# Half of the first edge stage's message product on GpSimd

## The chip, the cores and the metric

The kernel runs on one core of a Trainium2 chip. The metric is the time of one execution on the device, in microseconds (us). Three executions of the kernel before were timed; a fourth was profiled. TensorE multiplies matrices, VectorE, ScalarE and GpSimd work on tensors, and SyncE issues the transfers (DMA) between the chip's main memory and the on-chip buffer, SBUF.

## The reference

The reference is a graph network of two layers over 3125 nodes with 256 features and 50,000 edges, sorted by destination. Each layer adds attention over the edges and a token mixer, and then a feed-forward part with experts. What the change touches is the first layer's attention over the edges:

```python
h_src = h[src]
h_dst = h[dst]
alpha = jnp.einsum('ehd,hd->eh', h_src, a_src) + jnp.einsum('ehd,hd->eh', h_dst, a_dst)
enc = jax.nn.relu(edge_attr @ edge_W.T + edge_b).reshape(-1, H, D)
alpha = alpha + jnp.sum(enc * h_dst, axis=-1)
alpha = jnp.where(alpha >= 0, alpha, 0.2 * alpha)
amax = jax.ops.segment_max(alpha, dst, num_segments=n)
ex = jnp.exp(alpha - amax[dst])
...
out = jax.ops.segment_sum(h_src * attn[..., None], dst, num_segments=n)
```

There are 8 heads of 32 features (H and D here; `H` and `DH` in the kernel). The product of a source row's features with its head's weight is the message.

## The kernel before, in words

The kernel is a row of stages (norm, table, mixer, first edge stage, combine, experts, a second layer of the like), separated by barriers of all engines. `edges` is one function for both edge stages; `encoded` is true in the first. The 50,000 edges are padded to 51,200: 50 groups (`NG`) of 8 tiles (`GT`) of 128 edges, with an edge in each partition. A row of the source table holds 8 heads of 33 columns (32 features and a score) and 8 more scores: 264 columns for the message (`MSG`), 272 in all.

Every engine has its own program and walks over the 50 groups by the helper `groups` (the first and the last written out, the rest in a loop of two groups). All buffers that the stage reads or writes are double (`Gs`, `Gd`, `msg`, `O`, `same`, ...), and `b` is the group's half. Semaphores alone set the order.

For group n, VectorE does the score addition (line 645), four products of the encoder with the destination rows (line 649) with four reductions (line 691), the addition and the leaky maximum that give `alpha` (lines 658, 665), `same_dst`, a comparison that says which edges share a destination (line 629), two scans and a maximum over the sorted edges (lines 671 to 676), the borders of the next group (lines 637, 640), and the subtraction of the maximum (line 680). ScalarE then takes the exponential and writes it into the 33rd column of `msg` (line 601, semaphore `s_exp`). VectorE waits for that and multiplies the source features with it for all 8 tiles in one instruction (line 687, `s_msg`). `msg_step` is the number of tiles of one such instruction, `msgs` how many there are a group: 8 and 1 in the first stage, 2 and 4 in the second.

TensorE transposes `alpha` (line 560) and the maxima (line 566), makes the encoder of group n+1 (line 545), and only then sums the messages of group n-1 by destination (line 554, eight tiles, 16 matmul records). So the sums of a group start about a step after its messages are made. `same_dst` of group n waits until the sums of group n-2 are done, since it writes the buffer that they read. ScalarE moves the encoder's results (line 586) and the sums (line 595) from TensorE's memory to SBUF.

SyncE issues all transfers of the stage from one queue, in this order for group n: the chunk of group n+2 (`load_chunk`, lines 482 to 486) when this half of the destination buffers is used; then, after a wait for the messages of group n (line 83, through `gate`), the source and destination rows of group n+2 (`load_rows`, line 490); then the save of group n-1 (line 503). The wait is needed since the message reads the buffer `Gs` that the load overwrites. GpSimd has no work in the first edge stage; in the second it issues the gathers of the destination rows (line 533).

Of the kernel before, what the change touches and what calls it, by code (L numbers as in the profile page):

```python
# [11 lines left out]
ALU = mybir.AluOpType  # L12
# [15 lines left out]
EP = P  # L28
# [51 lines left out]
def gate(eng, sem, value, passed):  # L80

    eng.wait_ge(sem, value)
    eng.sem_inc(passed, 1)
# [330 lines left out]
def edges(nc, io, g, layer, src_rows, dst_from, sums_out, attr_parts):  # L414
# [6 lines left out]
    with Phase(nc, f"edges{layer}") as ph:  # L421
# [53 lines left out]

        loads, row_loads = (3, 2) if encoded else (2, 1)
        s_dst = g["got1"][1]
        msg_step = GT if encoded else 2
        msgs = GT // msg_step

        def load_chunk(sp, n, b):
            sp.dma_start(dstb[b][:, :, :].rearrange("p c e -> p (c e)"),
# [5 lines left out]
        def load_rows(sp, n, b):  # L488
            for to, rows in ((Gs[b], src_rows), (Gd[b], dst_from))[0:row_loads]:
                sp.dma_start(to[:, :, :], rows[bass.ds(n * GE, GE), :].rearrange("(c e) w -> e c w", e=EP)).then_inc(s_rows[b], 16)  # L490

        @block.sync
        def _(sp):
            for b in range(2):
                sp.sem_inc(s_saved[b], 16)
                load_chunk(sp, b, b)
                load_rows(sp, b, b)

            def save(n, b):

                gate(sp, s_out, n * GT + (SLOTS_O + GT), s_passed)
                gate(sp, s_max, n + 3, s_passed)
                sp.dma_start(sums_out[bass.ds(n * GE, GE), :].rearrange("(c e) w -> e c w", e=EP),
                             O[b][:, :, :]).then_inc(s_saved[b], 16)

            def group(n, k, b, before, after):
                gate(sp, s_used[b], 2 * (k + 1), s_passed)
                if encoded:
                    gate(sp, s_enc, n * (GT // 2) + (2 + GT // 2), s_passed)
                load_chunk(sp, n + 2, b)  # L510

                gate(sp, s_msg, n * msgs + msgs, s_passed)
                load_rows(sp, n + 2, b)
                if before:
                    save(n - 1, 1 - b)

            groups(sp, group)
            save(NG - 1, 1)
            for b in range(2):
                sp.wait_ge(s_chunk[b], 16 * loads * (NG // 2 + 1))  # L520
                sp.wait_ge(s_rows[b], 16 * row_loads * (NG // 2 + 1))
                sp.wait_ge(s_saved[b], 16 * (NG // 2 + 1))

        if not encoded:
            @block.gpsimd
            def _(pool):
                for n in range(NG):
                    if n >= 2:

                        gate(pool, s_chain, n - 1, s_passed)  # L530
                    for c in range(GT):
                        at = n * GT + c
                        pool.indirect_dma_start(Gd[n % 2][:, c, :], None, dst_from,  # L533
                                                bass.IndirectOffsetOnAxis(ap=g["dst1"][:, at:at + 1], axis=0)
                                                ).then_inc(s_dst[n % 2], 16)

        @block.tensor
        def _(pe):
            def encode(n, k, b):
                pe.wait_ge(s_chunk[b], 16 * loads * (k + 1))  # L540
                for q in range(GT // 2):

                    pe.wait_ge(s_enc, n * (GT // 2) + (q + 1))
                    for c in range(2):
                        mm = pe.matmul(p_e[0:EP, q % 2, c, :], attr[b][:, (2 * q + c) * EP:(2 * q + c + 1) * EP],
                                       enc_w[:, :], start=True, stop=True)
                    mm.then_inc(s_penc, 1)

            def sums(n, b):
                for c in range(GT):  # L550
                    if c % msg_step == 0:
                        pe.wait_ge(s_msg, n * msgs + (c // msg_step + 1))
                    pe.wait_ge(s_out, n * GT + (c + 1))
                    pe.matmul(p_o[0:EP, c % SLOTS_O, 0:MSG], same[b][:, c, :], msg[b][:, c, :],  # L554
                              start=True, stop=True).then_inc(s_sum, 1)

            def group(n, k, b, before, after):

                gate(pe, s_alpha, n + 1, s_passed)
                pe.transpose(p_t[0:GT * H, 0:EP], alpha[:, :, :].rearrange("p c h -> p (c h)"),  # L560
                             g["ident"][0:EP, 0:EP]).then_inc(s_aT, 1)
                gate(pe, s_top, n + 2, s_passed)

                gate(pe, s_mcopy, n + 1, s_passed)
                gate(pe, s_below, n + 1, s_passed)
                pe.transpose(p_m[0:EP, 0:GT * H], top[:, :], g["ident"][0:GT * H, 0:GT * H]).then_inc(s_mT, 1)  # L566
                if encoded and after:
                    encode(n + 1, k + b, 1 - b)
                if before:
                    sums(n - 1, 1 - b)  # L570


            pe.sem_inc(s_sum, 2 * GT)
            if encoded:
                encode(0, 0, 0)
            groups(pe, group)
            sums(NG - 1, 1)
# [46 lines left out]
        def _(v):  # L624
# [17 lines left out]
            def group(n, k, b, before, after):  # L642
                v.wait_ge(s_rows[b], 16 * row_loads * (k + 1))
                if encoded:
                    v.tensor_tensor(alpha0[:, :, :], score(b), Gd[b][:, :, MSG:ROW], ALU.add).then_inc(s_chain, 1)
                    for q in range(GT // 2):
                        v.wait_ge(s_enc, n * (GT // 2) + (q + 3))
                        e4 = enc[:, q, :, :].rearrange("p c (h w) -> p c h w", w=DH)
                        v.tensor_tensor(e4, e4, Gd[b][:, 2 * q:2 * q + 2, 0:MSG].rearrange("p c (h w) -> p c h w", w=HW)[:, :, :, 0:DH],
                                        ALU.mult).then_inc(s_prod, 1)  # L650
                        if q:
                            v.wait_ge(s_prod, n * (GT // 2) + q)
                            dots(q - 1)
                    v.wait_ge(s_prod, n * (GT // 2) + GT // 2)
                    dots(GT // 2 - 1)
                    v.wait_ge(s_encfree, n * (GT // 2) + GT)
                    v.wait_ge(s_chain, n * 2 + 1)
                    v.tensor_tensor(alpha0[:, :, :], alpha0[:, :, :], dot[:, :, :], ALU.add).then_inc(s_chain, 1)
                    v.wait_ge(s_chain, n * 2 + 2)
                else:  # L660
                    v.wait_ge(s_dst[b], 16 * GT * (k + 1))
                    v.tensor_tensor(alpha0[:, :, :], score(b), Gd[b][:, :, :], ALU.add).then_inc(s_chain, 1)
                    v.wait_ge(s_chain, n + 1)
                v.wait_ge(s_below, n + 1)
                v.scalar_tensor_tensor(alpha[:, :, :], alpha0[:, :, :], NEG_SLOPE, alpha0[:, :, :],
                                       ALU.mult, ALU.max).then_inc(s_alpha, 1)
                same_dst(n, k, b)

                v.wait_ge(s_aT, n + 1)
                v.wait_ge(s_pen, n + 2)  # L670
                v.tensor_tensor_scan(fwd[:, :], pen[:, 0:EP], p_t[0:GT * H, 0:EP], -BIG,
                                     ALU.add, ALU.max).then_inc(s_scan, 1)
                v.tensor_tensor_scan(bwd[:, ::-1], pen[:, 1:EP + 1][:, ::-1], p_t[0:GT * H, 0:EP][:, ::-1], -BIG,
                                     ALU.add, ALU.max).then_inc(s_scan, 1)
                v.wait_ge(s_scan, n * 2 + 2)
                v.tensor_tensor(top[:, :], fwd[:, :], bwd[:, :], ALU.max).then_inc(s_top, 1)  # L676
                if after:
                    borders(n + 1, k + b, 1 - b)
                v.wait_ge(s_mT, n + 1)
                v.tensor_tensor(below[:, :, :], alpha[:, :, :], p_m[0:EP, 0:GT * H].rearrange("p (c h) -> p c h", h=H),  # L680
                                ALU.subtract).then_inc(s_below, 1)
                v.wait_ge(s_exp, n + 1)

                for q in range(msgs):
                    part = slice(msg_step * q, msg_step * (q + 1))
                    to = msg[b][:, part, :].rearrange("p c (h w) -> p c h w", w=HW)
                    v.tensor_tensor(to[:, :, :, 0:DH], Gs[b][:, part, 0:MSG].rearrange("p c (h w) -> p c h w", w=HW)[:, :, :, 0:DH],  # L687
                                    to[:, :, :, DH:HW].to_broadcast([EP, msg_step, H, DH]), ALU.mult).then_inc(s_msg, 1)

            def dots(q):  # L690
                v.tensor_reduce(dot[:, 2 * q:2 * q + 2, :], enc[:, q, :, :].rearrange("p c (h w) -> p c h w", w=DH),
# [2241 lines left out]
```

## Time and profile before

| what | us |
|---|---|
| median of three executions | 4902.58 |
| lowest and highest | 4897.33 and 4902.94 |
| profiled execution | 4895.04 |
| its span from the first to the last instruction | 4893.3 |
| first edge stage, from the first to the last score addition | 1479.78 to 2050.30 |

One execution was recorded by the hardware profiler. The times in its rows count from the span's start. Busy times leave out waiting, so an engine that is busy 91% of a stretch can still set its length if its work is a chain with short waits in between.

### The profile page before, as it was taken

Reading aid. Unit: us, or ns where it says so; the run is one execution under the profiler, and the core shown is the slowest. Engines: PE = TensorE matmul, PEld = TensorE weight load, DVE = VectorE, ACT = ScalarE, POOL = GpSimd, SP = SyncE. Lnnn points to the kernel's source line nnn. Section 1 sums busy time; section 2 is a strip of 40 time slices with the busy share of each in tenths; the row PEclk is TensorE's granted clock in tenths of the full one; section 3 lists DMA queues with packets and bytes.
Section 4 is the critical chain, followed back from the end, with each engine's and each line's share of the span. In section 5 each row is a group of like instructions: output and inputs, shape, how many; then the busy total and the mean of one; then the engine's idle time right before and its main releaser. Section 6 shows DMA issues by size and latency. Waiting matters only on the chain. (4 is left out here: it accounts for less than half of the span.)

```text
span 4893.3 us, 57172 instructions
## 1 busy us (share of the span) xinstructions
PE 3683.4 (75%) x16622; PEld 2719.7 (56%) x16622; DVE 2441.7 (50%) x5321; ACT 1631.0 (33%) x3919; POOL 1851.9 (38%) x1842
## 2 busy tenths in 40 slices
PE   3759899898995676642799699668855555479998
PEld 3548677687773444421799577433334343347776
DVE  5743643645418999774000301687845555543333
ACT  2324344344334444401344233103213333023333
POOL 0047777777730000023111001777757777300000
PEclk8979999999996777766899899899967777689999
DMA  6036776767689999911799645666678888410000
GB/s 191 10 87 210 232 226 223 229 212 227 219 149 309 342 340 342 333 43 45 296 345 345 226 140 158 206 210 208 220 177 254 267 252 259 99 61 0 0 0 26
DMA packets 665012, 944.31 MB, mean 193 GB/s; under 512 B 81741, under 2 KB 595922, under 8 KB 657322
## 3 DMA queue, kind: packets, MB, share of 16 engines
q1 hardware_dynamic: 575330, 734.83, 46.0%
q0 software_dynamic: 80992, 196.78, 15.1%
q10 hardware_dynamic: 8496, 10.24, 0.6%
q8 instruction: 106, 1.74, 0.1%
q14 instruction: 88, 0.72, 0.0%
HBM read 597.90 MB, written 345.05 MB: 193 GB/s over the span
## 5 line engine op out<-in xcount | busy, mean ns | idle before, releaser
L554 PE MATMUL edges_ps_p_o<-edges_msg,edges_same 128*128 128x264 f32 x1600 | 568.5, 530 | 0.1
L554 PEld LDWEIGHTS edges_ps_p_o<-edges_msg,edges_same 128*128 128x128 f32 x1600 | 425.3, 273 | 127.6 <-issue 19.4
L1003 POOL DMA_INDIRECT mix_gathered<-table,idx_dst x416 | 419.7, 1009 | 141.8 <-issue 126.1
L533 POOL DMA_INDIRECT edges_rows_dst<-dtable,idx_dst x400 | 415.8, 1040 | 143.8 <-issue 125.7
L1003 POOL DMA_INDIRECT mix_gathered<-table,idx_src x416 | 417.2, 1003 | 134.3 <-issue 126.4
L595 ACT ACTIVATE edges_out<-edges_ps_p_o 128x264 f32<-128x264 f32 x800 | 311.8, 390 | 214.9 <-PE edges_ps_p_o L554 195.9
L1127 PE MATMUL mix_ps_d<-mix_w,mix_hid 128*128 128x256 f32 x1600 | 362.8, 380 | 0.0
L1110 PE MATMUL mix_ps_u<-HT_m,mix_w 128*128 128x384 f32 (+1 forms) x1280 | 354.0, 435 | 0.0
L1127 PEld LDWEIGHTS mix_ps_d<-mix_w,mix_hid 128*128 128x128 f32 x1600 | 297.9, 191 | 37.0
L2655 ACT ACTIVATE experts_h<-experts_ps_p,experts_bias,experts_scale 128x256 f32<-128x256 f32 (+1 forms) x320 | 197.4, 617 | 318.2 <-PE experts_ps_p L2607 230.4
L1110 PEld LDWEIGHTS mix_ps_u<-HT_m,mix_w 128*128 128x128 f32 x1280 | 246.0, 192 | 98.3
L747 POOL MEMSET combine_tab<- 128x6600 f32 x2 | 11.2, 5598 | 681.1 <-POOLq L76 681.1
L2685 DVE SCALAR_TENSOR_TENSOR X<-experts_ps_py,gates,X 128x256 f32 x200 | 96.7, 483 | 344.7 <-PE experts_ps_py L2630 344.4
L687 DVE TENSOR_TENSOR edges_msg<-edges_rows_src,edges_msg 128x512 f32<-128x512 f32 (+1 forms) x250 | 241.8, 1017 | 41.0 <-ACT edges_msg L601 41.0
L119 POOL DMA_INDIRECT tqueries_gathered<-table,tqueries_gather_at x224 | 212.4, 948 | 86.4 <-issue 68.5
L1455 DVE TENSOR_TENSOR XN<-XN,mix_ps_d 128x256 f32<-128x256 f32 x100 | 42.1, 421 | 360.2 <-PE mix_ps_d L1127 360.2
L1935 PE MATMUL moe_ps_u<-moe_xt,moe_w 128*128 128x128 f32 x1792 | 211.8, 277 | 8.8 <-ACT moe_xt L1964 8.8
L1935 PEld LDWEIGHTS moe_ps_u<-moe_xt,moe_w 128*128 128x128 f32 x1792 | 211.3, 194 | 12.2 <-DMA moe_w<-in_moe_blob 8.1
L394 PE MATMUL table_ps_ph<-table_wt,HT_g 128*128 128x272 f32 x900 | 214.0, 401 | 4.9 <-DVE table_wt L352 4.9
L1986 DVE TENSOR_TENSOR moe_y<-moe_ps_d,moe_w 128x256 f32<-128x256 f32 x56 | 23.8, 425 | 387.8 <-PE moe_ps_d L1944 387.8
L1269 ACT ACTIVATE mix_hid<-mix_ps_u,mix_b 128x256 f32<-128x256 f32 (+1 forms) x320 | 163.8, 526 | 155.0 <-PE mix_ps_u L1110 154.5
L566 PE MATMUL edges_ps_p_m<-ident,edges_top 64*128 64x64 f32 x100 | 29.5, 295 | 235.3 <-DVE edges_top L676 235.3
(389 smaller groups left out, 7357.3 us busy)
## 6 DMA issues: line engine op xcount, KB each, us to landing
moe_w<-in_moe_blob SPq DMA_DIRECT2D x56, 2182.0 KB, 10.1
edges_rows_src<-src_rows SPq DMA_DIRECT2D x104, 1088.0 KB, 6.1
sums<-edges_out SPq DMA_DIRECT2D x100, 1088.0 KB, 7.0
src_rows<-mix_gathered SPq DMA_DIRECT2D x52, 1088.0 KB, 5.2
dst_rows<-mix_gathered SPq DMA_DIRECT2D x52, 1088.0 KB, 5.2
edges_rows_dst<-dst_rows SPq DMA_DIRECT2D x52, 1088.0 KB, 8.8
edges_dstb<-in_dst_row SPq DMA_DIRECT2D x104, 512.0 KB, 6.1
table<-table_rows SPq DMA_DIRECT2D x45, 680.0 KB, 3.4
```

Of the source, the lines that this page charges most:

```text
L119: pool.indirect_dma_start(got_rows[n % 2][:, c, :], None, table, bass.IndirectOffsetOnAxis(ap=at[:, n * GT + c:n * GT + c + 1], axis=0)).t ...
L394: mm = pe.matmul(ph_[:, t % SLOTS, 0:ROW], turned[:, a, t * P:(t + 1) * P], wt[:, r % 2, a, :], start=(a == 0), stop=(a == HALF - 1))
L533: pool.indirect_dma_start(Gd[n % 2][:, c, :], None, dst_from, bass.IndirectOffsetOnAxis(ap=g["dst1"][:, at:at + 1], axis=0)).then_inc(s_ds ...
L554: pe.matmul(p_o[0:EP, c % SLOTS_O, 0:MSG], same[b][:, c, :], msg[b][:, c, :], start=True, stop=True).then_inc(s_sum, 1)
L595: act.activation(O[b][:, c, 0:MSG], p_o[0:EP, c % SLOTS_O, 0:MSG], ACT.Copy).then_inc(s_out, 1)
L687: v.tensor_tensor(to[:, :, :, 0:DH], Gs[b][:, part, 0:MSG].rearrange("p c (h w) -> p c h w", w=HW)[:, :, :, 0:DH], to[:, :, :, DH:HW].to_b ...
L1003: pool.indirect_dma_start(got_rows[side][n % 2][:, c, :], None, table, bass.IndirectOffsetOnAxis(ap=g[name][:, at:at + 1], axis=0)).then_i ...
L1110: mm = pe.matmul(pu[:, n % 4, 0:tiles[part] * P], w1[:, i, f * P:(f + 1) * P], turned[:, i, at], start=(i == 0), stop=(i == HALF - 1))
L1127: mm = pe.matmul(pd[:, bank, 0:D], hid[part][:, f, (j - first[part]) * P:(j - first[part] + 1) * P], w2[:, f, :], start=(f == 0), stop=(f ...
L1269: act.activation(hid[part][:, f, :], pu[:, n % 4, 0:tiles[part] * P], ACT.Gelu, bias=b1[:, f:f + 1]).then_inc(s["hid"], 1)
L1935: mm = pe.matmul(p_u[:, s % 2 * 2 + f // 4, f % 4 * P:(f % 4 + 1) * P], w1(s, i, f), xt[s % 2][:, i, :], start=(i == 0), stop=(i == HALF - 1))
L2655: act.activation(hid[:, m % 2, f, 0:width[part]], p_[:, f, 0:width[part]], ACT.Relu, bias=bias[:, layer, e * HALF + f:e * HALF + f + 1], s ...
```

## The change

In the first edge stage VectorE makes the message of a group's first four tiles only, and GpSimd that of the other four, by the same instruction on the same kind of views. The function `message` is called by both. GpSimd walks over the groups with `groups`, waits for the exponential and counts a new semaphore, `s_half`. Two waits for it are added: on SyncE behind the wait for VectorE's messages and ahead of the row loads, and on TensorE ahead of the fifth tile of the sums. In the second edge stage the instructions are those of before.

```diff
-        msg_step = GT if encoded else 2
-        msgs = GT // msg_step
+        msg_step = GT // 2 if encoded else 2
+        msgs = 1 if encoded else GT // msg_step
+        s_half = ph.sem("half")
...
                 gate(sp, s_msg, n * msgs + msgs, s_passed)
+                if encoded:
+                    gate(sp, s_half, n + 1, s_passed)
                 load_rows(sp, n + 2, b)
...
-        if not encoded:
+        def message(eng, b, c0):
+
+            part = slice(c0, c0 + msg_step)
+            to = msg[b][:, part, :].rearrange("p c (h w) -> p c h w", w=HW)
+            return eng.tensor_tensor(to[:, :, :, 0:DH], Gs[b][:, part, 0:MSG].rearrange("p c (h w) -> p c h w", w=HW)[:, :, :, 0:DH],
+                                     to[:, :, :, DH:HW].to_broadcast([EP, msg_step, H, DH]), ALU.mult)
+
+        if encoded:
+            @block.gpsimd
+            def _(pool):
+                def group(n, k, b, before, after):
+                    pool.wait_ge(s_exp, n + 1)
+                    message(pool, b, msg_step).then_inc(s_half, 1)
+
+                groups(pool, group)
+        else:
             @block.gpsimd
...
             def sums(n, b):
                 for c in range(GT):
-                    if c % msg_step == 0:
+                    if encoded and c == msg_step:
+                        pe.wait_ge(s_half, n + 1)
+                    elif c % msg_step == 0:
                         pe.wait_ge(s_msg, n * msgs + (c // msg_step + 1))
...
                 for q in range(msgs):
-                    part = slice(msg_step * q, msg_step * (q + 1))
-                    to = msg[b][:, part, :].rearrange("p c (h w) -> p c h w", w=HW)
-                    v.tensor_tensor(to[:, :, :, 0:DH], Gs[b][:, part, 0:MSG].rearrange("p c (h w) -> p c h w", w=HW)[:, :, :, 0:DH],
-                                    to[:, :, :, DH:HW].to_broadcast([EP, msg_step, H, DH]), ALU.mult).then_inc(s_msg, 1)
+                    message(v, b, msg_step * q).then_inc(s_msg, 1)
```

## Rows read from the trace of the kernel before

**Rows 1.** Stretches, us: busy us (instructions) by engine, granted clock, DMA share, GB/s.
```profile
1600.00:1700.00 100.00, 68.38 (x222) 44.09 (x220) 90.50 (x166) 48.47 (x129) 0.00 (x0) 0.75 1.09 344
...
1900.00:2000.00 100.00, 70.86 (x222) 45.91 (x220) 90.78 (x165) 48.57 (x127) 0.00 (x0) 0.73 1.07 338
```

**Rows 2.** One group in time: start, us, engine, line, operation [idle before, releaser].
```profile
1757.55 2.29 DVE L687 TENSOR_TENSOR edges_msg<-edges_rows_src,edges_msg 128x2048 f32<-128x2048 f32 x1 [0.38 <-ACT edges_msg L601]
...
1759.76 0.26 DVE L645 TENSOR_TENSOR edges_alpha<-edges_rows_src,edges_rows_dst 128x64 f32<-128x64 f32 x1
...
1760.10 0.39 SPq L490 DMA_DIRECT2D edges_rows_src<-src_rows  x1
...
1760.59 0.53 SPq L490 DMA_DIRECT2D edges_rows_dst<-dst_rows  x1
1761.13 0.68 DVE L691 TENSOR_REDUCE edges_dot<-edges_enc 128x16 f32<-128x512 f32 x1
...
1763.52 1.28 DVE L691 TENSOR_REDUCE edges_dot<-edges_enc 128x16 f32<-128x512 f32 x2
...
1768.68 0.32 ACT L601 ACTIVATE edges_msg<-edges_below 128x64 f32<-128x64 f32 x1 [3.32 <-DVE edges_below L680]
...
1771.24 0.26 DVE L645 TENSOR_TENSOR edges_alpha<-edges_rows_src,edges_rows_dst 128x64 f32<-128x64 f32 x1
```

**Rows 3.** Groups by form, first edge stage: count | busy us, mean ns | idle before.
```profile
L554 PE MATMUL edges_ps_p_o<-edges_msg,edges_same 128*128 128x264 f32 x800 | 291.0, 540 | 0.0
...
L687 DVE TENSOR_TENSOR edges_msg<-edges_rows_src,edges_msg 128x2048 f32<-128x2048 f32 x50 | 114.6, 2292 | 20.4 <-ACT edges_msg L601 20.4
...
L629 DVE TENSOR_TENSOR edges_same<-edges_dstb,idx_dst 128x1024 f32<-128x1024 int32 x50 | 61.3, 1225 | 8.3 <-PE edges_ps_p_o L554 5.0 <-issue 0.3
```

**Rows 4.** The first and the last of the 50 score additions, in time.
```profile
1479.78 0.26 DVE L645 TENSOR_TENSOR edges_alpha<-edges_rows_src,edges_rows_dst 128x64 f32<-128x64 f32 x1 [8.03 <-DMA edges_rows_dst<-dst_rows]
...
2050.30 0.26 DVE L645 TENSOR_TENSOR edges_alpha<-edges_rows_src,edges_rows_dst 128x64 f32<-128x64 f32 x1
```

**Rows 5.** VectorE's waits in the stage: total us, times, longest us.
```profile
DVE edges_same L629 <- PE edges_ps_p_o L554: 5.0, 10, 0.7
```

**Rows 6.** Sums, same_dst and the next sums in order of time.
```profile
1515.10 6.62 PE L554 MATMUL edges_ps_p_o<-edges_msg,edges_same 128*128 128x264 f32 x16
...
1521.86 1.23 DVE L629 TENSOR_TENSOR edges_same<-edges_dstb,idx_dst 128x1024 f32<-128x1024 int32 x1 [0.39 <-PE edges_ps_p_o L554]
...
1527.07 5.77 PE L554 MATMUL edges_ps_p_o<-edges_msg,edges_same 128*128 128x264 f32 x16
```

**Rows 7.** DMA: an issue's count, size, us to landing; then stretches as above.
```profile
edges_rows_dst<-dst_rows SPq DMA_DIRECT2D x52, 1088.0 KB, 8.8
...
1754.00:1760.00 6.00, 3.16 (x11) 1.59 (x12) 5.22 (x10) 2.79 (x8) 0.00 (x0) 0.69 1.13 358
1761.00:1762.50 1.50, 1.50 (x5) 1.11 (x4) 1.50 (x4) 0.69 (x2) 0.00 (x0) 0.50 0.83 217
```

**Rows 8.** Second edge stage: the stretch, and line 687 (ns min/median/max, starts).
```profile
3617.00:4190.00 573.00, 303.50 (x900) 222.49 (x900) 294.30 (x651) 182.26 (x551) 415.85 (x400) 0.74 0.83 251
...
L687 DVE TENSOR_TENSOR edges_msg<-edges_rows_src,edges_msg x200: 677/687/765, 3636.7 to 4179.7; 128x512 f32<-128x512 f32 x100
```

**Rows 9.** GpSimd's groups by form: two copies of one input.
```profile
L112 POOL COPY tqueries_gather_at<-idx_src 128x224 int32<-128x224 int32 x1 | 0.4, 367 | 7.9 <-POOLq L76 7.9
...
L112 POOL COPY tproj_gather_at<-idx_src 128x72 int32<-128x72 int32 x1 | 0.2, 240 | 268.9 <-POOLq L76 268.9
```

**Rows 10.** A copy on GpSimd beside VectorE's pairs, in order of time.
```profile
3135.45 0.28 POOL L112 COPY tkeys_gather_at<-idx_src 128x120 int32<-128x120 int32 x1 [8.55 <-POOLq L76]
3135.47 0.73 DVE L2163 TENSOR_TENSOR tkeys_ext<-XN,fac 128x256 f32<-128x256 f32 x2 [26.97 <-PEq L76]
...
3141.50 0.61 DVE L2163 TENSOR_TENSOR tkeys_ext<-XN,fac 128x256 f32<-128x256 f32 x2
...
3147.39 0.66 DVE L2163 TENSOR_TENSOR tkeys_ext<-XN,fac 128x256 f32<-128x256 f32 x2
```

## What the change will do: the prediction

> **What bounds the kernel now.** The kernel is a row of stages, one after another, so a change to one stage is worth what it does to that stage's length. The first edge stage is read in four steps. First the stretches [rows 1]: in four stretches of 100 us, of which the first and the last are shown, VectorE is busy some 91%, TensorE 68 to 71%, ScalarE under 50%, GpSimd not at all, and the DMA engines carry 338 to 344 GB/s. Then one group in order of time [rows 2]: the score addition (line 645) starts at 1759.76 and that of the next group at 1771.24, 11.48 us later. Between the two VectorE runs one instruction after another, and the group's only message product (line 687) comes last, 0.03 us after ScalarE's exponential. Third the forms [rows 3]: the product of 128x2048 takes 2.292 us, 50 times. Fourth the stage's length [rows 4]: from the first score addition at 1479.78 to the last at 2050.30 are 49 steps, 570.5 us, a mean of 11.64.
>
> So VectorE's chain sets the step, but two others are close. TensorE: `same_dst` waits for the sums of two groups before, ten times, 5.0 us in all [rows 5]. Its loop goes sums, `same_dst`, scans, transposition, encoding, sums. In [rows 6] the sums run 1515.10 to 1521.72, `same_dst` starts 0.14 later, and the next sums start 5.21 after that. The loop is the sums' own time plus 5.35, and the sums take 5.77 or 6.62 there, on a mean 291.0/50 = 5.82 [rows 3]: 11.17 for the loop. DMA: it reaches 358 GB/s where it never pauses, and falls to 217 for about 1.5 us just after the row loads are issued [rows 7]. At 358 throughout, the step's bytes (341 GB/s over 11.64 us) would need 11.1 us.
>
> **The change, part by part.** VectorE's product goes from 128x2048 to 128x1024. The nearest rows are 1.225 us for a 128x1024 product form (line 629) and 2.292 for the old one [rows 3]: 2.292 - 1.225 = 1.07 us less on the chain, 50 times, if nothing holds it up. VectorE's bare step would be 11.48 - 1.07 = 10.41.
>
> GpSimd gains 50 products of 128x1024 with two inputs in SBUF. Before has no such row. Its copies of one input take 240 ns for 72 elements and 367 for 224 [rows 9]: 0.836 ns an element over a fixed 0.18. With both operands read side by side the half takes 0.18 + 0.86 = 1.03 us; one after the other, 0.18 + 1.71 = 1.89. I take the second, since a product that needs two streams is nearer to two copies. The Trainium skill, page "GPSIMD Engine Reference", section "Elementwise — side-by-side cycle accounting", gives 4497 ns for a two-input addition of 2048 elements, which as an estimate makes about 2.25 us of a half.
>
> Who waits for GpSimd? TensorE's sums reach tile 4 one step later, so they lose nothing except in the last group (at most 1 us, once). On GpSimd itself nothing is queued behind the wait for the exponential but the next group. On SyncE the new gate stands before the row loads; behind it are those two loads, the save and the next group's chunk. Today the loads are issued 0.34 us after the score addition starts, and the later one, issued at 1760.59, lands 8.8 us later, about 1769.4, some 1.9 before its use [rows 2, 7]. A buffer is loaded again after two groups, so the test is over two steps: 9.24 us from score addition to the end of the exponential (1759.76 to 1769.00), then about 3.3 until GpSimd's half ends if it runs behind VectorE's, then 0.34 + 0.49 + 8.8 until the rows are there: 22.2, or 11.1 a step. That is hidden as long as the step is longer. The gate's own instructions are hidden by the same slack.
>
> Now the term that decides: does VectorE run at its own pace beside a GpSimd instruction that reads SBUF? Both halves are released by the same exponential, and behind VectorE's half come the score addition and two encoder products, all with two SBUF inputs. One place in the trace shows such an overlap [rows 10]: GpSimd copies 120 elements from 3135.45 while VectorE starts a two-input pair at 3135.47. That pair takes 0.73 us; the next two pairs of the same form, without the copy, take 0.61 and 0.66. The loss is 0.07 to 0.12 us, about the 0.10 us (120 x 0.836 ns) in which the copy reads. Per element read it is 0.6 to 1.0 ns; for the 2048 elements of GpSimd's half, 1.2 to 2.05 us. Against this stands the second edge stage, where GpSimd issues gathers for 415.85 of 573 us beside the same line 687 [rows 8], and the product keeps its 687 ns (765 at most): issuing gathers costs VectorE next to nothing. The loss is thus bounded by 0 and 2.05 us a group. A loss below nothing is excluded, since GpSimd's half takes no other work off VectorE. I take the upper end, 2.05: the new instruction reads tensors as the copy does and not as the gathers do, it reads a broken pattern (32 of 33 columns, and an operand that repeats) where the copy's was flat, and the copy started 0.02 us ahead of VectorE, so that some of its reading may have lain before the overlap.
>
> The Trainium skill speaks against the change here: page "SBUF — State Buffer", section "Who interferes with whom", says that a VectorE instruction with two SBUF inputs contends with a GpSimd instruction that reads SBUF, that the lock is exclusive, and that the loser waits for the whole instruction. The one overlap in this trace agrees in size (0.07 to 0.12 us lost beside 0.10 of reading); with the page's 2.25 us for the half the sum below would be some 10 us higher, 4953.
>
> Sum: the step becomes 11.48 - 1.07 + 2.05 = 12.46 us. TensorE's loop, even with sums of 6.62 (11.97), and the loads (11.1) then lie below it. Against the mean of 11.64 that is +0.82 a step, 49 times: +40 us. The profiled execution took 4895.04 us for a span of 4893.3, so it would take 4935; the median of the runs, 4902.58, is 7.5 higher, and the forecast is made for it: 4943.
>
> **The rivals.** *No contention.* GpSimd reads beside VectorE without loss, as its gathers do. The chain falls to 10.41, and the next bound is TensorE's loop (11.17) or DMA (11.1). The gain is at most 0.47 a step, 23 us; if the dip in the DMA rate stays (1.5 us at 217 instead of 358, worth 0.6), the step is 11.7 and nothing is gained. In between, -15 us: 4888. It decides as soon as VectorE loses less than about 0.8 us a group, since 10.41 + 0.8 reaches the other two bounds. For it speaks [rows 8], against it [rows 10].
>
> *Light contention.* VectorE loses the lower end, 1.2 us: its step is 11.6, and TensorE's waits stay as they are. Between -5 and +8 us: 4903, no change to be seen.
>
> *GpSimd is starved instead.* VectorE always goes first, and GpSimd advances only in the one-input reductions (line 691). The first lies 1.37 us behind the score addition and the last pair 3.76 behind [rows 2]; 1.71 us of reading then end about 4.3 us behind the score addition, and the gate on SyncE holds the row loads until 4.5. Two steps are 9.24 + 1.2 + 4.5 + 0.34 + 0.49 + 8.8 = 24.6, so 12.3 a step, +0.65: about +31 us, 4934. VectorE would then wait for rows, which it does only once before the change.
>
> *Longer blocking.* GpSimd's half takes 2.4 us and a hand-over of 0.2 comes on top: 11.48 - 1.07 + 2.6 = 13.0, +67 us: 4970.
>
> **How the numbers follow.** Forecast (VectorE loses about 2 us a group) 0.50, its own range 4920 to 4965; starved GpSimd 0.12; longer blocking 0.05; light contention 0.13; no contention 0.20. A difference under 0.2%, about 10 us, can't be told from no change here. Faster by more than that 0.20, within it 0.13, slower 0.67. The range reaches from 4884, inside the no-contention case, to 4972, past the longer blocking; about 0.15 is left out, most of it below.
>
> **What would show it.** In the profile of the changed kernel: VectorE's line for the message with 128x1024 at 1.2 us, and GpSimd's at 1.9 to 2.3. The loss would show as longer records, or as a gap of some 2 us, at VectorE's message, at the score addition or at the first encoder products, right where GpSimd's half runs; the score additions would stand 12.4 us apart; `same_dst` would not wait for TensorE any more, and the DMA rate of the stage would fall to about 320 GB/s. Row loads issued about 3.7 us after the exponential instead of 2.6 belong to it. If the score additions stand 11.2 apart with `same_dst` waiting for TensorE in most groups, the no-contention case holds. If VectorE waits for the rows' DMA, the starved case does. The prediction is wrong if VectorE's two-input records beside GpSimd's half keep the durations of before.

## The result and the profile after

The kernel with the change takes 4934.07 us (median of five executions), the kernel before 4902.58. The ratio is 1.0072, with a 95% interval of 1.0057 to 1.0087: slower by 28 to 43 us, 31.5 by the medians. The forecast was 4943, slower by 40.

One group of the changed kernel in order of time. GpSimd (POOL) now stands beside VectorE (DVE); line 531 is `message`, called by both engines, 665 the score addition, 669 the encoder products. These are the rows that answer to [rows 2].

```profile
1752.64 0.31 ACT L621 ACTIVATE edges_msg<-edges_below 128x64 f32<-128x64 f32 x1 [3.52 <-DVE edges_below L700]
...
1752.99 1.23 DVE L531 TENSOR_TENSOR edges_msg<-edges_rows_src,edges_msg 128x1024 f32<-128x1024 f32 x1 [0.38 <-ACT edges_msg L621]
1753.03 2.99 POOL L531 TENSOR_TENSOR edges_msg<-edges_rows_src,edges_msg 128x1024 f32<-128x1024 f32 x1 [9.20 <-ACT edges_msg L621]
...
1754.13 1.97 DVE L665 TENSOR_TENSOR edges_alpha<-edges_rows_src,edges_rows_dst 128x64 f32<-128x64 f32 x1
...
1756.03 1.28 DVE L669 TENSOR_TENSOR edges_enc<-edges_enc,edges_rows_dst 128x512 f32<-128x512 f32 x2
1756.28 0.39 SPq L491 DMA_DIRECT2D edges_rows_src<-src_rows  x1
...
1766.37 1.97 DVE L665 TENSOR_TENSOR edges_alpha<-edges_rows_src,edges_rows_dst 128x64 f32<-128x64 f32 x1
```

VectorE's half takes 1.23 us, as a product of that size should. GpSimd is released 0.04 us after VectorE and its record lasts until 1756.02. The score addition, 0.26 us before the change, now starts at 1754.13 and ends at 1756.10, just behind GpSimd's end. So the saved microsecond is there, and the next instruction of VectorE spends 1.7 us standing still. It is not shown as idle time: the wait is inside the instruction's record. Nothing in the program asks for that wait. The score addition has a semaphore for its rows alone, and it reads the other half of the double buffers, not the one that GpSimd works on.

The groups of the stage by form, as [rows 3], and then the score addition by itself (ns min, median, max, first and last start), as [rows 4]:

```profile
L531 POOL TENSOR_TENSOR edges_msg<-edges_rows_src,edges_msg 128x1024 f32<-128x1024 f32 x50 | 149.4, 2988 | 502.7 <-ACT edges_msg L621 502.7
...
L665 DVE TENSOR_TENSOR edges_alpha<-edges_rows_src,edges_rows_dst 128x64 f32<-128x64 f32 x50 | 96.9, 1938 | 6.1 <-DMA edges_rows_dst<-dst_rows 6.1
L531 DVE TENSOR_TENSOR edges_msg<-edges_rows_src,edges_msg 128x1024 f32<-128x1024 f32 x50 | 61.3, 1225 | 20.4 <-ACT edges_msg L621 20.4
```
```profile
L665 DVE TENSOR_TENSOR edges_alpha<-edges_rows_src,edges_rows_dst x50: 259/1972/1974, 1474.2 to 2071.0; 128x64 f32<-128x64 f32 x50
```

The line of the message fell from 2.292 to 1.225 us, -1.07. The line of the score addition rose from 0.254 to 1.972 (medians), +1.72. Together +0.65 us a group. The 49 steps take 596.8 us instead of 570.5, a mean of 12.18 instead of 11.64.

Two stretches of the stage, as [rows 1], and VectorE's waits, as [rows 5]:

```profile
1600.00:1700.00 100.00, 69.31 (x216) 44.89 (x215) 92.18 (x157) 47.11 (x123) 23.90 (x8) 0.72 1.03 326
...
1900.00:2000.00 100.00, 69.25 (x216) 44.34 (x215) 92.22 (x155) 47.76 (x125) 26.15 (x9) 0.72 1.02 327
```
```profile
DVE edges_msg L531 <- ACT edges_msg L621: 18.3, 48, 0.4
DVE edges_below L700 <- PE edges_ps_p_m L586: 3.9, 21, 0.2
DVE edges_same L649 <- issue: 0.3, 1, 0.3
```

VectorE still reads as 92% busy, though 1.7 of each 12.2 us is standing still; the busy share alone would have hidden the loss. `same_dst` no longer waits for TensorE, and the DMA rate fell from 341 to 326 GB/s: both are slack that the longer step opened.

### The profile page after: what moved, and what is told of

It reads as the page before. It is cut to its first block and busy times, and to the rows that moved or that the text cites. A ratio compares the mean times of both kernels' runs of the same rounds, so it can differ in the third digit from the quotient of the medians.

```text
span 4932.3 us, 57375 instructions
## 1 busy us (share of the span) xinstructions
PE 3686.8 (75%) x16622; PEld 2714.0 (55%) x16622; DVE 2473.5 (50%) x5321; ACT 1633.9 (33%) x3919; POOL 2010.9 (41%) x1892
## 5 line engine op out<-in xcount | busy, mean ns | idle before, releaser
L531 POOL TENSOR_TENSOR edges_msg<-edges_rows_src,edges_msg 128x1024 f32<-128x1024 f32 x50 | 149.4, 2988 | 502.7 <-ACT edges_msg L621 502.7
L580 PE MATMUL edges_ps_p_t<-ident,edges_alpha 128*64 128x128 f32 x100 | 30.5, 305 | 254.1 <-DVE edges_alpha L685 254.1
L1952 PEld LDWEIGHTS moe_ps_u<-moe_xt,moe_w 128*128 128x128 f32 x1792 | 210.9, 194 | 12.2 <-DMA moe_w<-in_moe_blob 8.1
L531 DVE TENSOR_TENSOR edges_msg<-edges_rows_src,edges_msg 128x512 f32<-128x512 f32 (+1 forms) x250 | 188.5, 804 | 41.0 <-ACT edges_msg L621 41.0
```

The lines of the kernel that those rows point to most:

```text
L531: return eng.tensor_tensor(to[:, :, :, 0:DH], Gs[b][:, part, 0:MSG].rearrange("p c (h w) -> p c h w", w=HW)[:, :, :, 0:DH], to[:, :, :, DH ...
L1952: mm = pe.matmul(p_u[:, s % 2 * 2 + f // 4, f % 4 * P:(f % 4 + 1) * P], w1(s, i, f), xt[s % 2][:, i, :], start=(i == 0), stop=(i == HALF - 1))
```

## The experiments

The theory (A): a GpSimd instruction that reads SBUF and a VectorE instruction with two inputs from SBUF run one after the other, and VectorE loses GpSimd's reading time. The rivals: GpSimd's half is simply 3 us long (B), the loss is a fixed price of a hand-over (C), any reading by VectorE is slowed (D), any access by GpSimd holds it (E), only two-input instructions of GpSimd do (F), late rows remain (G).

**GpSimd's half first, VectorE's after it**

```diff
                 v.wait_ge(s_exp, n + 1)

+                if encoded:
+                    v.wait_ge(s_half, n + 1)
                 for q in range(msgs):
                     message(v, b, msg_step * q).then_inc(s_msg, 1)
```

> GpSimd makes its half of the message first, and VectorE starts its half only when GpSimd is done, so that nothing of VectorE runs beside it. Theory A (the two engines' instructions that read two tensors of SBUF run one after the other, and GpSimd's half by itself takes 1.9 us): GpSimd's record falls from 2.99 to about 1.9 us, the score addition is back at 0.25 us, the step is 11.48 - 1.07 + 1.9 + 0.2 for the hand-over = 12.5 us, about +42 us on the kernel before: 4945. Rival B (GpSimd's half takes 3.0 us by itself, because of its broken pattern, and VectorE is merely slowed while it runs): the record stays at 3.0, the step is about 13.6 us, 5000.

Measured: 4944.52 us, ratio 1.0086 (1.0068 to 1.0105). The order of time:

```profile
1764.51 1.95 POOL L531 TENSOR_TENSOR edges_msg<-edges_rows_src,edges_msg 128x1024 f32<-128x1024 f32 x1 [10.46 <-ACT edges_msg L621]
1766.56 1.23 DVE L531 TENSOR_TENSOR edges_msg<-edges_rows_src,edges_msg 128x1024 f32<-128x1024 f32 x1 [2.48 <-POOL edges_msg L531]
1767.70 0.25 DVE L665 TENSOR_TENSOR edges_alpha<-edges_rows_src,edges_rows_dst 128x64 f32<-128x64 f32 x1
```

GpSimd's half by itself takes 1.95 us, not 2.99: 1.04 us of its record in the changed kernel is waiting for VectorE's half. The score addition is back at 0.25. Rival B falls. With the two halves forced into a row the kernel is only some 10 us slower by the medians, 0.38 us a step in the profiles, than with the halves "side by side": little of the 1.95 us had run in parallel.

**Two tiles instead of four on GpSimd**

```diff
-        msg_step = GT // 2 if encoded else 2
+        msg_step = GT - 2 if encoded else 2
...
-            part = slice(c0, c0 + msg_step)
+            part = slice(c0, min(c0 + msg_step, GT))
...
-                                     to[:, :, :, DH:HW].to_broadcast([EP, msg_step, H, DH]), ALU.mult)
+                                     to[:, :, :, DH:HW].to_broadcast([EP, part.stop - c0, H, DH]), ALU.mult)
```

> GpSimd makes two tiles of the message, VectorE six. Theory A, with a loss of 0.836 ns per element that GpSimd reads (2 x 512): VectorE saves 0.53 us and loses 0.86, the score addition takes about 1.1 us, the step is 11.48 + 0.33 = 11.8 us, about +15 us on the kernel before: 4918. Rival C (the loss is a fixed price of handing over between the engines, 1.7 us whatever the size): the score addition stays at 1.97 us, the step is 12.66, 4952.

Measured: 4917.44 us, ratio 1.0032 (1.0020 to 1.0044). One group:

```profile
1755.91 1.76 DVE L531 TENSOR_TENSOR edges_msg<-edges_rows_src,edges_msg 128x1536 f32<-128x1536 f32 x1 [0.38 <-ACT edges_msg L621]
1755.95 2.64 POOL L531 TENSOR_TENSOR edges_msg<-edges_rows_src,edges_msg 128x512 f32<-128x512 f32 x1 [9.47 <-ACT edges_msg L621]
1757.58 1.09 DVE L665 TENSOR_TENSOR edges_alpha<-edges_rows_src,edges_rows_dst 128x64 f32<-128x64 f32 x1
```

The score addition takes 1.09 us, 0.83 more than before: half of the 1.72 of four tiles. The loss goes with what GpSimd reads, and rival C falls. A tile moved to GpSimd saves VectorE 0.27 us and costs it 0.42.

**One input instead of two**

```diff
-                def group(n, k, b, before, after):
+                for n in range(NG):
                     pool.wait_ge(s_exp, n + 1)
-                    message(pool, b, msg_step).then_inc(s_half, 1)
-
-                groups(pool, group)
+                    pool.tensor_copy(msg[n % 2][:, msg_step:GT, :].rearrange("p c (h w) -> p c h w", w=HW)[:, :, :, 0:DH],
+                                     Gs[n % 2][:, msg_step:GT, 0:MSG].rearrange("p c (h w) -> p c h w", w=HW)[:, :, :, 0:DH]).then_inc(s_half, 1)
```

The copy writes the elements that the product writes, and reads its source features; the 50 groups are written out here instead of looped over.

> GpSimd's half is not multiplied: GpSimd copies its 128x1024 source elements into the message, with one input instead of two, so that the output has half of the messages without their weights. Theory A with a price of 0.836 ns per element read: GpSimd waits for VectorE's half and then reads for 0.86 us, its record is about 2.1 us, the score addition takes 0.25 + 0.86 = 1.1 us, VectorE's chain is 11.3 and the step 11.3 to 11.5: 4885 to 4896. Rival F (only an instruction with two inputs takes the lock): the score addition stays at 0.25 us. Rival C (a fixed price of 1.7 us): 1.97 us, 4934.

Measured: 4891.70 us, ratio 0.9978 (0.9968 to 0.9987). The copy by form, and the score addition:

```profile
L539 POOL COPY edges_msg<-edges_rows_src 128x1024 f32<-128x1024 f32 x50 | 104.8, 2097 | 519.6 <-ACT edges_msg L620 519.6
```
```profile
L664 DVE TENSOR_TENSOR edges_alpha<-edges_rows_src,edges_rows_dst x50: 259/1056/1059, 1484.1 to 2045.8; 128x64 f32<-128x64 f32 x50
```

One input costs VectorE 0.80 us where two cost 1.72. Rival F falls (a copy holds VectorE up too), and the loss is again that of the elements read, 0.78 to 0.84 ns each.

**Writing only**

```diff
-                def group(n, k, b, before, after):
+                for n in range(NG):
                     pool.wait_ge(s_exp, n + 1)
-                    message(pool, b, msg_step).then_inc(s_half, 1)
-
-                groups(pool, group)
+                    pool.memset(msg[n % 2][:, msg_step:GT, :].rearrange("p c (h w) -> p c h w", w=HW)[:, :, :, 0:DH], 0.0).then_inc(s_half, 1)
```

> GpSimd's half is not computed: in its place GpSimd sets the same 128x1024 elements to zero, which writes SBUF and reads nothing, so that the output lacks half of the messages. Theory A (what VectorE waits for is GpSimd's reading of SBUF): the score addition is back at 0.25 us, GpSimd's record is about 1.05 us, VectorE's chain is 10.4 us a step and the next bounds set it (TensorE's loop 11.2, DMA 11.1): 11.2 to 11.5 us, 4882 to 4896. Rival E (any access of GpSimd to SBUF holds VectorE up): the score addition takes 0.25 + 0.86 = 1.1 us and VectorE's chain 11.3.

Measured: 4887.66 us, ratio 0.9973 (0.9960 to 0.9987). GpSimd and the score addition by form, then VectorE's waits for rows, and the issues of the destination rows (count, size, us to landing), as [rows 7]:

```profile
L539 POOL MEMSET edges_msg<- 128x1024 f32 x50 | 47.7, 953 | 570.7 <-ACT edges_msg L619 570.7
L663 DVE TENSOR_TENSOR edges_alpha<-edges_rows_src,edges_rows_dst 128x64 f32<-128x64 f32 x50 | 13.0, 260 | 40.9 <-DMA edges_rows_dst<-dst_rows 40.9
```
```profile
DVE edges_alpha L663 <- DMA edges_rows_dst<-dst_rows: 34.3, 46, 1.1
```
```profile
edges_rows_dst<-dst_rows SPq DMA_DIRECT2D x50, 1088.0 KB, 11.4
```

GpSimd writes the same elements beside VectorE's half, and VectorE loses nothing. Rival E falls. This run is also the price of the no-contention case: with VectorE's chain 1.07 us shorter the step is still 11.42, mostly because VectorE now waits for rows in 46 steps, 0.70 us a step on the mean. The rows take 11.4 us to land, 8.8 before. The gain is 13 us by the ratio, not the 50 x 1.07 = 53 that the shorter instruction would suggest.

**GpSimd's half beside the reductions**

```diff
                     for q in range(GT // 2):
                         ...
-                        if q:
-                            v.wait_ge(s_prod, n * (GT // 2) + q)
-                            dots(q - 1)
                     v.wait_ge(s_prod, n * (GT // 2) + GT // 2)
-                    dots(GT // 2 - 1)
+                    for q in range(GT // 2):
+                        dots(q)
...
                     pool.wait_ge(s_exp, n + 1)
+                    if after:
+                        pool.wait_ge(s_prod, (n + 1) * (GT // 2) + GT // 2)
```

> VectorE makes the four encoder products one after the other and then the four reductions (2.4 us, one input each); GpSimd's half of a group waits for the encoder products of the next group, so that it runs beside the reductions. Theory A: no record of VectorE is longer than in the kernel before, GpSimd's is about 1.9 us, VectorE's own chain is 10.4 us a step; but the row loads are issued some 4.6 us after the score addition instead of 0.34, and two steps then hold 9.24 + 1.2 + 4.6 + 0.34 + 0.49 + 8.8 = 24.7 us: VectorE waits for rows, the step is 12.3, 4935. Rival D (VectorE is slowed by GpSimd's reading whatever its own inputs are): the reductions grow by 1.7 us in all.

Measured: 5019.07 us, ratio 1.0237 (1.0219 to 1.0254), far more than expected. One step (line 667 is the score addition, 708 the reductions):

```profile
1752.61 0.26 DVE L667 TENSOR_TENSOR edges_alpha<-edges_rows_src,edges_rows_dst 128x64 f32<-128x64 f32 x1 [3.03 <-DMA edges_rows_dst<-dst_rows]
...
1755.30 2.46 DVE L708 TENSOR_REDUCE edges_dot<-edges_enc 128x16 f32<-128x512 f32 x4
1755.35 1.95 POOL L531 TENSOR_TENSOR edges_msg<-edges_rows_src,edges_msg 128x1024 f32<-128x1024 f32 x1 [11.86 <-DVE edges_enc L671]
...
1758.04 0.52 SPq L491 DMA_DIRECT2D edges_rows_dst<-dst_rows  x1
...
1766.89 0.26 DVE L667 TENSOR_TENSOR edges_alpha<-edges_rows_src,edges_rows_dst 128x64 f32<-128x64 f32 x1 [3.71 <-DMA edges_rows_dst<-dst_rows]
```

The contention is gone: four reductions in 2.46 us and GpSimd's half in 1.95, side by side. In the last kernel of this section GpSimd has no work in the stage, and the four take as long:

```profile
1762.39 2.47 DVE L692 TENSOR_REDUCE edges_dot<-edges_enc 128x16 f32<-128x512 f32 x4
```

So rival D falls for the reductions; no other VectorE instruction with one input was put beside GpSimd. But the expectation of the step was wrong. It spread the late rows over two steps. GpSimd's half of group n now waits for the products of group n+1, and the rows loaded behind it are those of group n+2, so the whole delay lies between one score addition and the next: 5.43 us from 1752.61 to the second issue at 1758.04, and 8.5 (the stage's median) until the rows land: 13.9, measured 14.28 here and 13.98 on the mean.

**The same with the destination rows loaded early**

```diff
-        def load_rows(sp, n, b):
-            for to, rows in ((Gs[b], src_rows), (Gd[b], dst_from))[0:row_loads]:
+        def load_rows(sp, n, b, which=slice(0, row_loads)):
+            for to, rows in ((Gs[b], src_rows), (Gd[b], dst_from))[which]:
...
                 load_chunk(sp, n + 2, b)
+                if encoded:
+                    gate(sp, s_prod, n * (GT // 2) + GT // 2, s_passed)
+                    load_rows(sp, n + 2, b, slice(1, 2))
                 gate(sp, s_msg, n * msgs + msgs, s_passed)
                 if encoded:
                     gate(sp, s_half, n + 1, s_passed)
-                load_rows(sp, n + 2, b)
+                load_rows(sp, n + 2, b, slice(0, 1))
```

> As the kernel with GpSimd's half beside the reductions, but the destination rows, which the message does not read, are loaded as soon as the encoder products of their group are done; only the source rows wait for the message. Theory A: VectorE does not wait for rows any more, its chain is 10.4 us, and the next bounds hold the step: TensorE's loop (11.2) and the DMA rate (11.1). The step is 11.2 to 11.5 us, the time 4882 to 4896. Rival D (reductions are slowed as well): the step is 10.4 + 1.7 = 12.1, 4925.

Measured: 4929.06 us, ratio 1.0051 (1.0036 to 1.0066): a miss. VectorE's waits:

```profile
DVE edges_alpha L670 <- DMA edges_rows_src<-src_rows: 76.4, 44, 3.0
```

The source rows are still late, by 1.7 us in each of 44 steps; the mean step is 12.31. What the expectation left out is that the source rows still wait for GpSimd: in the group at 1756.68 they are issued 5.0 us behind the score addition, and they take 7.4 to land (the stage's median), 12.4 in all from one score addition to the next.

**The source rows in two parts, with four and with two tiles on GpSimd**

```diff
                 gate(sp, s_msg, n * msgs + msgs, s_passed)
+                load_rows(sp, n + 2, b, slice(1, 2))
                 gate(sp, s_half, n + 1, s_passed)
-                load_rows(sp, n + 2, b, slice(0, 1))
+                load_rows(sp, n + 2, b, slice(2, 3))
```

Here `load_rows` has three parts: the destination rows, the source rows of VectorE's tiles, and those of GpSimd's.

> GpSimd's four tiles beside the reductions, destination rows loaded early, and the source rows loaded in two parts: the tiles of VectorE's half when its product is done, those of GpSimd's half when GpSimd is done. If the late source rows were the only thing that held the kernel with early destination rows (it waited for them 76 us in all), VectorE waits for rows hardly at all, and the step is set by TensorE's loop (11.2) and DMA (11.1): 11.2 to 11.5 us, 4882 to 4896, faster than the kernel before. Rival G (the second part, issued about 5 us after the score addition, still lands late): VectorE waits 0.5 us or more a step for the source rows, the step is 11.8 to 12.1.

> The same with two tiles on GpSimd and six on VectorE: VectorE's chain is 10.9 us, GpSimd's half takes 1.05 us and ends 0.85 us sooner. If late rows are what is left, this has fewer waits than with four tiles; the step is 11.2 to 11.4 us, 4880 to 4893. Rival G: VectorE still waits for the source rows, half as long as with four tiles, and the step is 11.5 to 11.8.

Measured with four tiles: 4892.34 us, ratio 0.9979 (0.9967 to 0.9990). With two: 4890.11 us, ratio 0.9967 (0.9956 to 0.9979). Both beat the kernel before, by 0.2 to 0.3%, and so the changed one. VectorE's waits for the source rows, first with four tiles, then with two, and the stretch of the kernel with two:

```profile
DVE edges_alpha L674 <- DMA edges_rows_src<-src_rows: 32.0, 41, 1.4
```
```profile
DVE edges_alpha L674 <- DMA edges_rows_src<-src_rows: 9.3, 25, 0.7
```
```profile
1700.00:1800.00 100.00, 71.67 (x230) 46.94 (x229) 89.76 (x166) 50.76 (x133) 9.60 (x9) 0.75 1.12 346
```

The steps are 11.43 and 11.45 us. Rival G holds in its mechanism for four tiles (VectorE still waits), not in its size. With four tiles the waits for rows eat most of the gain: from the 11.73 us of the order-only kernel below, less 1.07 us of VectorE's product, plus 32.0/49 of waiting, come 11.31. With two tiles it is VectorE's own chain that sets most of the step: 11.73, less the 0.53 us by which its product is shorter, plus 9.3/49, make 11.39. The 0.06 to 0.12 us a step that are left are not isolated. Both kernels stand at 343 to 349 GB/s, against 338 to 344 before, which is the same bytes in a shorter step.

**The order alone**

```diff
                 load_chunk(sp, n + 2, b)
+                if encoded:
+                    gate(sp, s_prod, n * (GT // 2) + GT // 2, s_passed)
+                    load_rows(sp, n + 2, b, slice(1, 2))
                 gate(sp, s_msg, n * msgs + msgs, s_passed)
-                load_rows(sp, n + 2, b)
+                load_rows(sp, n + 2, b, slice(0, 1))
```

This is an edit of the kernel before; the products stand ahead of the reductions as above.

> A control: the kernel before, VectorE making the whole message, with the two other edits of the kernels that beat it: the four encoder products ahead of the four reductions, and the destination rows loaded early. If the gain of those kernels comes from taking work off VectorE, the step here stays at that of the kernel before, 11.6 us, since VectorE's chain of 11.5 is unchanged: 4893 to 4908. If the gain comes from the order and the early rows, the step is 11.4 to 11.5 us and the time about that of those kernels, 4890.

Measured: 4907.00 us, ratio 1.0014 (1.0003 to 1.0026), the step 11.73. Without work taken off VectorE the two other edits gain nothing, and cost a little. The load in two parts isn't in this control, but there are no late rows for it to mend here, since VectorE waits for rows only ahead of the first group. The gain of the two kernels with split source rows comes from GpSimd's share of the work.

The mean step of each kernel, from its first to its last score addition over 49, beside its ratio:

| kernel | step, us | 49 steps against before, us | ratio |
|---|---|---|---|
| before | 11.64 | | 1 |
| the change | 12.18 | +26.3 | 1.0072 |
| GpSimd first | 12.56 | +44.8 | 1.0086 |
| two tiles | 11.92 | +13.5 | 1.0032 |
| one input | 11.46 | -8.9 | 0.9978 |
| writing only | 11.42 | -10.9 | 0.9973 |
| beside the reductions | 13.98 | +114.6 | 1.0237 |
| the same, destination rows early | 12.31 | +32.6 | 1.0051 |
| source rows split, four tiles | 11.43 | -10.4 | 0.9979 |
| source rows split, two tiles | 11.45 | -9.6 | 0.9967 |
| order only | 11.73 | +4.1 | 1.0014 |

## Why the prediction was right

**What bounds the stage** was read rightly: VectorE's chain. The write-only run shows the nearness of the next bound as well: 1.07 us off the chain gave 0.22 a step.

**The saving** of 1.07 us was right to the hundredth (2.292 to 1.225).

**GpSimd's half** was put at 1.89 us, from the slope of two copies taken twice; it takes 1.95 alone. The larger estimate that stands beside it, 2.25, was too high.

**The loss on VectorE** was the term that decided, and its sign came from the one overlap in the trace, [rows 10]. Its size was taken too high: 2.05 us from the upper end of that overlap, measured 1.72. The lower end, 1.2, was too low as well. What fits all three sizes is the plain reading time of [rows 9], 0.836 ns an element: 2048 elements 1.71 (1.72 measured), two tiles 0.86 (0.83), one input 0.86 (0.80). A single record was thin ground for the sign: the other 24 pairs of that line take 0.61 to 0.67 us, so 0.73 stands out, but it is also the first of them, and nothing in [rows 10] tells a first record's cost from GpSimd's. An overlap of 0.1 us can point to the sign; the size is better taken from the longer rows. The mis-sized term is 0.33 us a step, 16 us. The counter-evidence, [rows 8], was weighed rightly: issuing gathers beside VectorE says nothing about an instruction that reads tensors.

The Trainium skill, page "SBUF — State Buffer", section "Who interferes with whom", says that a VectorE instruction with two SBUF inputs contends with a GpSimd instruction that reads SBUF, not with one that only writes, and that the lock is exclusive. The runs agree on each point: GpSimd waits 1.04 us for VectorE's half, the score addition then waits 1.72 for GpSimd (of the 1.95 that GpSimd's instruction takes alone), the zeroing costs VectorE nothing, and the reductions, with one input, run beside GpSimd undisturbed.

**The path to the sum.** The step was forecast at 12.46 and came to 12.18; with 1.72 in place of 2.05 it would have been 12.13. Nothing else moved into the chain, as forecast: no wait for TensorE's sums, none for rows behind the first group's, the row loads 3.33 us behind the exponential (3.7 forecast). The stage accounts for 26.3 of the 31.5 us: 0.65 us in 49 steps are 32, less the 5.0 that VectorE had waited for the sums. For the stage the forecast of 40 was 14 too high, and that the whole came within 9 is in part luck, since 5 us more came from elsewhere. These aren't settled: no run isolates them, and parts whose instructions are the same differ by more between profiled executions. The second edge stage's 49 steps took 542.5 us in the one of before and 553.0 in the one of after; over all the kernels here they took 542.5 to 555.1, the longest with the order alone, where GpSimd's work is that of before. Before and after, by the same score addition in that stage:

```profile
L662 DVE TENSOR_TENSOR edges_alpha<-edges_rows_src,edges_rows_dst x50: 256/260/275, 3631.3 to 4173.8; 128x64 f32<-128x64 f32 x50
```
```profile
L682 DVE TENSOR_TENSOR edges_alpha<-edges_rows_src,edges_rows_dst x50: 255/261/286, 3656.5 to 4209.5; 128x64 f32<-128x64 f32 x50
```

**The rivals.** No contention was priced at 15 us of gain, and the write-only run, which has no contention, gave 13. The starved case did not occur, and its price of 31 us was wrong: it spread the late rows over two steps, where they lie in one. There GpSimd's half would wait for the reductions of the next group, so the delay starts at that group's score addition; in the forecast itself GpSimd's half waits for no later group, and the test over two steps holds. The experiment beside the reductions, with its rows just as late, lost 117 us.

## What to carry to other kernels

Before work goes from VectorE to GpSimd, look at what VectorE does in that time: a two-input VectorE instruction and a GpSimd instruction that reads SBUF share next to no time here, and such a move costs more than it saves: 0.42 us for 0.27 a tile, the sizes of a GpSimd that reads its two operands one after the other. Here it paid only beside VectorE's reductions, which have one input, and then the buffers that GpSimd frees later must not hold up a load; here that took two more edits for a gain of 0.2 to 0.3%. A loss of this kind shows as a long record of an innocent instruction, not as idle time, so compare each line's mean with that of before.

## What was not expected of the hardware

A GpSimd copy of 1024 elements a partition, an instruction with one input, holds VectorE's two-input addition up for 0.80 us, while zeroing as many elements (0.95 us) leaves it at 0.26. And GpSimd, released 0.04 us behind VectorE, waits for VectorE's product to end with its record already running: 2.99 us beside it, 1.95 alone. A record's length on either engine is therefore no measure of its work where the two overlap.
